# Mean stage of a two-layer graph network: two stores issued from ScalarE's queue instead of the sync engine's

## What was changed

The edge-row store and the `pqy` store leave the sync engine's program and are issued by ScalarE. ScalarE issues the `pqy` store of the group before between `norm` and `turned`, and the edge-row store after `turned`; the first eight edge groups are stored by it ahead of the loop. The sizes, the buffers and the conditions of the stores stay as they were.

```diff
@@ sync engine
-                def store_edges(j, u):
-                    g = H * j + u
-                    sp_wait(dst_set, g + 1)
-                    sp_wait(gathered[u], 16 * T * (j + 1))
-                    sp.dma_start(v.edge_rows[bass.ds(g * T * P, T * P), :].rearrange("(p k) c -> p (k c)", p=P),
-                                 got[:, u, :, :].rearrange("p k c -> p (k c)")).then_inc(rows_stored[u], 16)
...
-                def store(i, u):
-
-                    g = H * i + u
-                    sp_wait(pq_ready, g + 1)
-                    sp_wait(y_ready, g + 1)
-                    sp.dma_start(v.pqy_tab[bass.ds(g * WP, WP), :].rearrange("(w p) c -> p w c", p=P),
-                                 pqy[:, u, :, 0:3 * C]).then_inc(stored[u], 16)
...
                 def edge_loads(j, u):
 
                     n = at(j, u, 1)
                     if not (isinstance(n[0], int) and n[0] >= EDGE_STEPS):
                         load_idx(*n)
-                    if before(j, u):
-                        store_edges(*before(j, u))
-                    if isinstance(j, int) and j == EDGE_STEPS - 1 and u == H - 1:
-                        store_edges(j, u)
...
                         if edges_at(i, u):
                             edge_loads(*edges_at(i, u))
-                        if before(i, u):
-                            store(*before(i, u))
                 pipe(sp, step)
-                store(STEPS - 1, H - 1)
-                for u in range(H):
-                    sp.wait_ge(stored[u], 16 * STEPS)
-                    sp.wait_ge(rows_stored[u], 16 * EDGE_STEPS)
@@ ScalarE
+                def store_edges(j, u):
+                    g = H * j + u
+                    wait(act, dst_set, g + 1)
+                    wait(act, gathered[u], 16 * T * (j + 1))
+                    act.sem_inc(act_turn, 1)
+                    act.dma_start(v.edge_rows[bass.ds(g * T * P, T * P), :].rearrange("(p k) c -> p (k c)", p=P),
+                                  got[:, u, :, :].rearrange("p k c -> p (k c)")).then_inc(rows_stored[u], 16)
+
+                def finished_edges(j, u):
+
+                    if before(j, u):
+                        store_edges(*before(j, u))
+                    if isinstance(j, int) and j == EDGE_STEPS - 1 and u == H - 1:
+                        store_edges(j, u)
+
+                def store(i, u):
+
+                    g = H * i + u
+                    wait(act, pq_ready, g + 1)
+                    wait(act, y_ready, g + 1)
+                    act.sem_inc(act_turn, 1)
+                    act.dma_start(v.pqy_tab[bass.ds(g * WP, WP), :].rearrange("(w p) c -> p w c", p=P),
+                                  pqy[:, u, :, 0:3 * C]).then_inc(stored[u], 16)
...
                         norm(i, u)
+                        if before(i, u):
+                            store(*before(i, u))
                         turned(i, u)
+                        if edges_at(i, u):
+                            finished_edges(*edges_at(i, u))
+
+                for j, u in first_edges:
+                    finished_edges(j, u)
                 pipe(act, step)
                 outputs(STEPS - 1, H - 1)
+                store(STEPS - 1, H - 1)
+                for u in range(H):
+                    act.wait_ge(stored[u], 16 * STEPS)
+                    act.wait_ge(rows_stored[u], 16 * EDGE_STEPS)
```

## The computation

```python
h = jnp.maximum(_layernorm(x, axis=-1), 0.0)
x = x + _L0_gnn_ref(h, src, dst)          # mean of h[src] over the edges of each dst
h = jnp.maximum(_layernorm(x, axis=-1), 0.0)
x = x + _L1_gnn_ref(h, edge_index, edge_attr_4, W_node, b_node, ..., beta_msg)
# _L1_gnn_ref:
#   node_feat = mlp(h, W_node, ...)        # relu, then a norm over all nodes
#   edge_feat = mlp(edge_attr, W_edge, ...)
#   message   = mlp(concat[h[row], h[col], edge_feat], W_msg, ...)
#   return segment_sum(message, col) + node_feat
```

## The kernel as it stood

| | before |
|---|---|
| median time | 1869.28 us |
| profiled execution: its time, its span | 1855.04 us, 1853.5 us |
| TensorE, VectorE, ScalarE, GpSimd busy over the span | 78%, 63%, 50%, 45% |
| mean stage, 450 to 1020 us: data moved by the DMA engines | 129.40 MB, mean 227 GB/s |
| of it through the queue of the sync engine | 112.95 MB |
| `pqy` store: KB each, median from issue to landing | 576.0 KB, 3.3 us |
| edge-row store, row load: KB each | 196.0 KB, 73.5 KB |

### Its profile

One profiled execution on the slowest core, in us unless ns is written; L12 is line 12 of the kernel. 1 busy time (PEld: TensorE's weight loads), 2 busy tenths in 40 slices (PEclk: granted clock), 3 DMA queues, 4 the chain that ended last, 5 costly groups with the idle time before them and its releaser, 6 DMA issues. The chain is left out here.

```text
span 1853.5 us, 41718 instructions
## 1 busy us (share of the span) xinstructions
PE 1446.5 (78%) x8932; PEld 1083.6 (58%) x8932; DVE 1161.7 (63%) x4078; ACT 930.5 (50%) x2267; POOL 843.2 (45%) x849
## 2 busy tenths in 40 slices
PE   6888525058888888888888599889999999997893
PEld 2222113047667666677676377677777777776892
DVE  6777675447766676767775256666666666666451
ACT  6999900025555555555554245555656656555000
POOL 1001100456666666666661376566666666660000
PEclk9999995569999999999998689999999999999897
DMA  4555590157878887788886298889889989986999
GB/s 130 189 174 177 174 47 9 49 146 228 240 228 233 232 240 223 231 234 233 235 236 161 62 198 211 196 212 211 206 214 212 214 208 207 213 202 155 287 356 262
DMA packets 544771, 364.95 MB, mean 197 GB/s; under 512 B 404767, under 2 KB 505891, under 8 KB 544712
## 3 DMA queue, kind: packets, MB, share of 16 engines
q1 hardware_dynamic: 402678, 243.48, 50.3%
q0 software_dynamic: 28592, 58.30, 13.2%
q10 hardware_dynamic: 113442, 62.54, 12.6%
HBM read 203.90 MB, written 160.21 MB: 196 GB/s over the span
## 5 line engine op out<-in xcount | busy, mean ns | idle before, releaser
L1421 POOL DMA_INDIRECT gotmp<-h_tab,idxmp x400 | 412.8, 1032 | 332.6 <-DMA edge_rows<-gotmp 119.0
L1779 POOL DMA_INDIRECT gotmq<-pqy_tab,shared x395 | 404.9, 1025 | 274.8 <-DMA edge_rows<-gotmq 121.0
L1552 PE MATMUL ps_omp<-w_cat,htmp 97*128 97x288 f32 x784 | 223.6, 430 | 70.3 <-ACT htmp L1605 70.3
L1533 PE MATMUL ps_aggmp<-ermp,hotmp 96*128 96x97 f32 x1568 | 193.5, 278 | 67.2 <-DVE hotmp L1460 67.2
L1533 PEld LDWEIGHTS ps_aggmp<-ermp,hotmp 96*128 96x128 f32 x1568 | 195.9, 196 | 78.1 <-issue 67.4
L1552 PEld LDWEIGHTS ps_omp<-w_cat,htmp 97*128 97x128 f32 x784 | 144.9, 195 | 128.4 <-ACT htmp L1605 51.9
L1929 PE MATMUL ps_qmq<-qmq,hot_tmq 128*128 128x128 f32 x1264 | 183.7, 289 | 42.0 <-ACT hot_tmq L1991 39.1
L1929 PEld LDWEIGHTS ps_qmq<-qmq,hot_tmq 128*128 128x128 f32 x1264 | 153.6, 192 | 103.6 <-ACT hot_tmq L1991 90.7
L376 PE MATMUL ps_e<-x,w_e 4*96 4x500 f32 x200 | 177.6, 1057 | 39.2 <-DMA x<-in_ea_t 38.2
L1611 ACT ACTIVATE mommp<-mommp,eps 128x4 f32<-128x4 f32 x98 | 29.1, 297 | 332.5 <-DVE mommp L1494 328.1
L1845 DVE TENSOR_TENSOR accmq<-accmq,sqmq 128x384 f32<-128x384 f32 x158 | 88.0, 557 | 123.2 <-ACT sqmq L2003 120.5
(11 more groups left out here) (192 smaller groups left out, 2407.2 us busy)
## 6 DMA issues: line engine op xcount, KB each, us to landing
pqy_tab<-pqymp SPq DMA_DIRECT2D x98, 576.0 KB, 3.3
ermq<-edge_rows SPq DMA_DIRECT2D x632, 49.0 KB
ermp<-edge_rows SPq DMA_DIRECT2D x392, 73.5 KB
st_tab<-s_tmq ACTq DMA_DIRECT2D x79, 280.0 KB
s_tfin<-st_tab SPq DMA_DIRECT2D x79, 280.0 KB, 5.5
edge_rows<-gotmp SPq DMA_DIRECT2D x100, 196.0 KB
edge_rows<-gotmq ACTq DMA_DIRECT2D x79, 245.0 KB
qmq<-pqy_tab SPq DMA_DIRECT2D x79, 240.0 KB
```

The source lines that it names most:

```text
L1421: pool.indirect_dma_start(got[:, u, k, 0:C], None, v.h1_tab[:, :], bass.IndirectOffsetOnAxis(ap=idx[:, u, 0, k:k + 1], axis=0)).then_inc(g ...
L1533: m = pe.matmul(ps_agg[:, u * 512 + w * A1:u * 512 + (w + 1) * A1], hot[:, u, w * SLOTS + r, :], er[:, u, w, r * ROW:r * ROW + A1], start= ...
L1552: m = pe.matmul(ps_o[:, w * 512:w * 512 + 3 * C], ht[:, u, w * P:(w + 1) * P], v.w_cat[:, :], start=True, stop=True)
L1779: pool.indirect_dma_start(got[:, j % R, k, 0:C], None, p_rows[:, :], bass.IndirectOffsetOnAxis(ap=v.src3[:, c:c + 1], axis=0)).then_inc(ga ...
```

## Measured

Slower: a run takes 2.4% more time than it did.

The kernel became slower: 1918.31 us, the median of 4 runs, against 1867.8 us, the median of 4 runs of the kernel before on the same chip; the ratio is 1.0237 with an interval of 1.014 to 1.0334. One of the four runs, 1943.7 us, was in a slower state of the chip, and the ratio leaves it out. The profiled execution took 1908.41 us with a span of 1906.6 us, 53.1 us more than before.

A forecast was written before the change was run, and what follows sets the result against it. The prediction took the mean stage's serial TensorE and ScalarE loop, some 6.3 us of a 6.48 us turn, as the bound. Of 17 us from late rows over 98 turns it counted on 11, giving 1858 us, between 1845 and 1873.

The forecast's parts named there:

- The step that failed: Mean stage, sync engine: two issues of about 0.4 us fewer let loads of rows start roughly a microsecond earlier.
- the loop of products, outputs, norm, transpose and turned: Mean stage: this serial loop of TensorE and ScalarE sets the pace, some 6.3 us a turn, and keeps its length.
- ScalarE hides both issues: Mean stage: product store falls into ScalarE's 0.73 us wait for the transpose, edge store into the products' 2.20 us.
- the gain to be had: Mean stage: 0.17 us over 98 turns is 17 us; two thirds of it, 11 us, was counted on.
- 0.17 us a turn: Mean stage: part of a 6.48 us turn outside the loop, put down to rows arriving late for VectorE.
- The way to the other side: ScalarE stands at the edge store for gathered rows; 0.2 us a turn make 1889 us; slower by over 0.5%: chance 0.13.

## Afterwards

### Why the prediction was wrong

The prediction said 1858 us, faster by 11 us; the change made the kernel slower, 1918.31 against 1867.8 us.

**The main cause: the edge store goes out later in the turn.** The change moved this store from 2.4 us ahead of `turned`, ScalarE's write of the transposed rows, to 0.4 us behind it (medians): 2.8 us later in the turn. The two buffers of gathered rows come free only when this store has landed; so the gathers of two groups later start later, and the sync engine, whose index load waits for those gathers, stands there ahead of its loads of rows: 117.8 us from 450 to 950 us, against 8.5 before. The rows come late, a turn gets longer than the TensorE–ScalarE loop, and TensorE's granted clock falls to about half (0.53 from 590 to 612 us) for some turns. The 89 turns from the second group on took 610.5 us, against 569.8 before. With the same store issued from the same queue, but ahead of the product store and of `turned`, they took 565.3 us and the kernel 1854.17 us (ratio 0.9981 to the kernel before, 1856.88 us on that chip); with this store alone put back, 565.3 and 1859.51 us. Delaying it still further in the unchanged kernel, on the sync engine, made that 7.6% slower.

Rows of the traces give the margin, as an estimate. In the changed kernel an edge store went out at 583.02 us, the gather that waited for its buffer started at 585.87, and the index load that waits for that gather went out at 594.30 us: 11.3 us, which is also the median of such stretches in that kernel from 450 to 950 us. Two turns of 6.35 us are 12.7 us. Before, the store followed the index load by 0.8 us, which leaves 11.9 us: just enough. In the changed kernel it was 2.5 us behind in the turn shown, which leaves 10.2 us: too little. With the edge store first it was 1.2 us behind, which leaves 11.5 us.

**The step that failed** is that the sync engine's loads of rows could start a microsecond earlier, because it has two issues fewer. It counted what the sync engine issues and not what it waits for. Its time went into the wait at the index load, which stands in the same program ahead of the loads of rows: they started 2.40 us after their buffer was free (median, worked out from the timelines from 450 to 950 us), against 1.56 before, 0.8 us later and not 1 us earlier. With the product store alone taken from the sync engine the step holds: the loads started 0.48 us after the buffer was free, and the 89 turns took 565.3 us, 6.35 each. The prediction asked of the edge store only whether its issue is hidden on ScalarE, and not when it lands.

**Right:** the loop of products, outputs, norm, transpose and turned sets the pace and keeps its length (6.31 or 6.39 us in undisturbed turns), and ScalarE hides both issues; the product store, though, goes out during `norm` and not in the 0.73 us of waiting for the transpose. **Mis-sized:** the gain to be had. The prediction took 0.17 us a turn from a mean of 6.48 us, but that mean held the last turns of the stage, three of which took 8.6 to 10.4 us, in part at the lower clock. Without the ends the turns before took 6.40 us, and the best seen is 6.35: 4.5 us over 89 turns, not 11 or 17. Nor did the rows come faster for having no 576 KB store ahead of them in the queue: with the product store alone moved, VectorE had them 4.5 us after the first load was issued, against 4.0 before (medians, where it stood for them). In the last seven turns the gain was lost again: they took 69.6 us with the product store alone moved, and 76.8 with the edge store issued ahead of it, against 53.2 before.

**The way to the other side** named the right meeting place, gathered rows that are not in, but the wrong engine: it had ScalarE standing at the edge store. In the loop ScalarE found the gathers landed, since the sync engine waited for the same ones earlier in the turn. In the changed kernel ScalarE stood so once, at the two last edge stores, which follow each other (timeline of the kernel after; ScalarE's idle time ahead of the root stands in brackets):

```profile
1027.03 9.36 ACTq L1562 DMA_DIRECT2D edge_rows<-gotmp  x2
...
1036.44 0.30 ACT L1610 ACTIVATE mommp<-mommp,eps 128x4 f32<-128x4 f32 x1 [12.31 <-DMA gotmp<-h_tab,idxmp]
```

That turn took 16.88 us, and the last seven took 9.7 us more than before. Of the 53.1 us by which the span grew, 40.7 are thus in the 89 turns and 9.7 at the end. That the stand is what the end lost is not shown: with the edge stores left on the sync engine ScalarE had no such stand, and the last seven turns took 69.6 us.

**Open:** how much the late store costs in other ways than the index load. With four index buffers in place of two the index load no longer waits for the held-up gather, and the turns won back 26.8 of 40.7 us while the store stayed 4.6 us behind the index load; three of the turns still took over 7.8 us. There the loads of rows started promptly, 0.43 us after their buffer was free, but the rows came 5.4 us after the first load was issued, against 4.0 before (medians): what is left lies at least in part in how long the loads take, and why is open. That kernel's time as a whole (1900.91 us) stayed high; its message stage, with unchanged code, took 32 us longer, for a reason that is open too.

### What to carry to other kernels

A store that frees a buffer is on the path of whatever fills that buffer next, so when it is moved to another engine, follow its landing to the next fill, and that to every in-order program that waits for the fill. Ask where in the turn the new place is, not only whether the issue is hidden there: here 2.6 us of the same turn, from 2.2 us ahead of `turned` to 0.4 us behind it, separated no loss from a loss of 2.4%. And take the mean of a turn from the steady turns, since a few at the ends can hold most of the excess.

### What the hardware showed beyond that

A small lateness can cost far more than itself. One turn of 7.21 us in place of 6.35 was followed by two of 10.35 and 10.47 us, in which the granted clock was 0.53 and the products took 4.15 us in place of 2.20: TensorE ran at 1.2 in place of 2.4 GHz. In the changed kernel the 11 turns above 7.8 us hold together 30.9 us beyond 6.35 us a turn, the 30 merely late ones 14.8 us. The Trainium skill (TensorE: Matmul & The Clock Gate, What's actually happening) says that the clock is gated by how busy the engine has recently been; the trace agrees in that TensorE was less busy in the turn before the fall: 5.52 of the 7 us from 583 to 590 us, at full clock, against 5.81 of 7 on the mean of the kernel before (414.96 of 500). Not every late turn was followed by a fall.

Spreading the stores over two queues brought no more data through: 235 GB/s with both stores on ScalarE's queue (edge store first), 234 with the products there, 233 with all on the sync engine. The Trainium skill (DMA: Bandwidth & Descriptors, Issuing engines are not separate DMA queues) says that DMAs of all issuing engines run on the same DMA engines, and that issuing from several saves only the issue time; these three numbers don't contradict it, but they can't show it, since it is the loop of TensorE and ScalarE that sets how many turns, and so how many bytes, there are to move.
